# Local-attention stack: new slot order, V stationary, root applied last, band mask added by TensorE

## The edit

- The slot order on each engine is new. Probabilities times V comes one slot later (s-4) and first on TensorE; the exponential is the last instruction of ScalarE's slot.
- V is the stationary operand of that product (64 columns), and the transposed probabilities move (128 columns). The result comes out transposed, so the transposes of O and its scaling are gone. The probabilities are scaled instead, on GpSimd, before their transposes.
- The band mask is put into the score banks by two bf16 products of an identity with the mask; the scores accumulate on it. VectorE takes the negated maximum from PSUM. ScalarE reads PSUM in four exponentials (one per head) with the maximum as bias and their sums accumulated.
- VectorE does both halves of the rotation straight from the QK bank; GpSimd takes the root, adds the halves and multiplies by the root. The rotation tables are made once per layer.

```diff
 # TensorE, slot s
+i = s - 4
+    pe.wait_ge(pts_ready, i + 1); pe.wait_ge(v_ready, i + 1); pe.wait_ge(ots_ready, i)
+    for h in range(HG):
+        r0 = DH * (h % 2)
+        last = mm(bPVO[r0:r0 + DH, (h // 2) * P:(h // 2 + 1) * P], Vs[k % 4][:, h, :],
+                  PTs[k % 2][:, (h % 2) * 2 + h // 2, :], start=True, stop=True)
+i = s - 2
+    pe.wait_ge(qkt_ready, i + 1); pe.wait_ge(exp_ready, i)
+    for r in range(2):
+        mm(bSIM[:, r, 0:2 * P], ident_bf[:], band_bf[:].rearrange("p i j -> p (i j)"), start=True, stop=False,
+           skip_group_check=True)
+    for h in range(HG):
+        last = mm(bSIM[:, h % 2, ...], qkT[k % 2][r0:r0 + DH, h // 2, :],
+                  qkT[k % 2][r0:r0 + DH, 2 + h // 2, :], start=False, stop=h >= 2, skip_group_check=True)
...
-    pe.wait_ge(exp_ready, i + 1)
+    pe.wait_ge(pn_ready, i + 1)
-        last = nc.tensor.transpose(bPT[:, h * P:(h + 1) * P], pr[(k + 1) % 2][:, h, :], ident)
+        last = nc.tensor.transpose(bPT[:, h * P:(h + 1) * P], pn[(k + 1) % 2][:, h, :], ident)
...
-        last = mm(bPVO[:, h * 65:h * 65 + 65], PTs[(k + 1) % 2][:, (h % 2) * 2 + h // 2, :], V65[(k + 1) % 4][:, h, :],
-                  start=True, stop=True)
...
-        last = nc.tensor.transpose(bPVO[:, j * P:(j + 1) * P], O[(k + 1) % 2][:, j * P:(j + 1) * P], ident)
 # ScalarE: Gelu comes first in its slot (k = 0, 2, 4), the exponential last
-    act.wait_ge(sub_ready, i + 1)
-    fn(pr[k % 2][:], sc[k % 2][:], ACT.Exp).then_inc(exp_ready, 1)
+    act.wait_ge(mx_ready, i + 1)
+    for h in range(HG):
+        last = fn(pr[k % 2][:, h, :], bSIM[:, h // 2, (h % 2) * P:(h % 2 + 1) * P], ACT.Exp, bias=nmx[k % 2][:, h:h + 1],
+                  accum_out=psums[k % 2][:, h:h + 1])
+    last.then_inc(exp_ready, 1)
 # VectorE
-    V.tensor_tensor(masked[:]..., sims, band, ALU.add)
-    V.tensor_reduce(mx[:], masked[:], axis=AX_X, op=ALU.max)
-    V.tensor_tensor(O[(k + 1) % 2][:]..., pv[:, :, 0:DH], rec..., ALU.mult)
-    V.tensor_tensor(sc[k % 2][:], masked[:], mx..., ALU.subtract)
-    V.tensor_tensor(qn[:]..., bQK[:]..., rq..., ALU.mult)
-    V.tensor_tensor(u1[:]..., qn[:]..., tabA..., ALU.mult)
+    V.reciprocal(rec[(k + 1) % 2][:], psums[(k + 1) % 2][:]).then_inc(rec_ready, 1)
+    V.tensor_reduce(nmx[k % 2][:]..., sims, axis=AX_X, op=ALU.max, negate=True).then_inc(mx_ready, 1)
+    V.tensor_tensor(u1[:]..., bQK[:]..., tabA..., ALU.mult)
+    V.tensor_tensor(u2[:]..., bQK[:]...[:, :, ::-1, :], tabB[:]..., ALU.mult).then_inc(u12_ready, 1)
 # GpSimd
-    for a in range(2):
-        for lo, hi in ((0, DH // 2), (DH // 2, 0)):
-            last = T(dst[:, :, lo:lo + DH // 2], src[:, :, hi:hi + DH // 2], tabB[...], ALU.mult)
-    T(u[k % 2][:], u1[:], u2[:], ALU.add).then_inc(u_ready, 1)
+    T(pn[(k + 1) % 2][:], pr[(k + 1) % 2][:], rec[(k + 1) % 2]..., ALU.mult).then_inc(pn_ready, 1)
+    T(ua[:], u1[:], u2[:], ALU.add).then_inc(ua_ready, 1)
+    T(u[k % 2][:]..., ua[:]..., rq..., ALU.mult).then_inc(u_ready, 1)
```

More of the change, by code:

```diff
@@ L113, in program @@
         causal_bf = sb("causal_bf", [P, 4, P], BF16)
+        band_bf = sb("band_bf", [P, 2, P], BF16)
         row_scale = pack[:, C_ROWS:C_ROWS + 4]
@@ L123, in program @@
         m_rstd = sb("m_rstd", [P, 1])
-        qln = [sb(f"qln{i}", [P, D]) for i in range(2)]
-        cst = [sb(f"cst{i}", [P, D]) for i in range(2)]
+        qln = [arena[:, 8, i * D:(i + 1) * D] for i in range(2)]
+        cst = [arena[:, 8, (2 + i) * D:(3 + i) * D] for i in range(2)]
         V33 = [sb(f"V33_{i}", [P, MH, MD + 1]) for i in range(2)]
@@ L166, in program @@
         tabA = sb("tabA", [P, 2, DH])
-        tabB = sb("tabB", [P, 2, DH])
-        qn = half(0, 1)
+        tabB = sb("tabB", [P, 2 * HG, DH])
+        ua = half(0, 1)
         u1 = half(1, 0)
@@ L172, in program @@
         qkT = [half_by(3, i, 4) for i in range(2)]
-        masked = half_by(6, 0, HG)
-        mx = sb("mx", [P, HG])
-        sc = [half_by(4, i, HG) for i in range(2)]
+        masked = [half_by(6, i, HG) for i in range(2)]
+        nmx = [sb(f"nmx{i}", [P, HG]) for i in range(2)]
         pr = [half_by(5, i, HG) for i in range(2)]
+        psums = [sb(f"psums{i}", [P, HG]) for i in range(2)]
+        rec = [sb(f"rec{i}", [P, HG]) for i in range(2)]
+        pn = [half_by(4, i, HG) for i in range(2)]
         PTs = [sb(f"PTs{i}", [P, HG, P]) for i in range(2)]
[L178 to L181, removed]
+        Vs = [sb(f"Vs{i}", [P, HG, DH]) for i in range(4)]
+        OTs = [region(7, OC), region(8, OC)]
         xs = sb("xs", [P, 2, P])
@@ L210, in program @@
         out_done = sem("out_done")
-        qk_done, v_done, sim_done, pv_done, ot_done, pt_done, tr_done = [
-            sem(n) for n in ("qk_done", "v_done", "sim_done", "pv_done", "ot_done", "pt_done", "tr_done")]
+        qk_done, v_done, sim_done, pv_done, pt_done, tr_done = [
+            sem(n) for n in ("qk_done", "v_done", "sim_done", "pv_done", "pt_done", "tr_done")]
         wo_done, w1_done, w2_done, xt_done, sh_done, zt_done = [
@@ L254, in sweep @@
         def sweep(eng, body):
-            body(0)
+            body(0, fresh=True)
             body(1)
@@ L268, in sweep @@
                 body(n, split=False, refill=n == (L - 1) * NPAIR - 1)
-            with eng.Fori((L - 1) * NPAIR, NT) as n:
+            body((L - 1) * NPAIR, split=False, fresh=True)
+            with eng.Fori((L - 1) * NPAIR + 1, NT) as n:
                 body(n, split=False)
@@ L343, in body @@
                     g, second = k % GROUPS, k // GROUPS
+                    i = s - 4
+                    if live(i, TS):
+                        pe.wait_ge(pts_ready, i + 1)
+                        pe.wait_ge(v_ready, i + 1)
+                        if due(i):
+                            pe.wait_ge(ots_ready, i)
+                        for h in range(HG):
+                            r0 = DH * (h % 2)
+                            last = mm(bPVO[r0:r0 + DH, (h // 2) * P:(h // 2 + 1) * P], Vs[k % 4][:, h, :],
+                                      PTs[k % 2][:, (h % 2) * 2 + h // 2, :], start=True, stop=True)
+                        last.then_inc(pv_done, 1)
+                    i = s - 2
+                    if live(i, TS):
+                        pe.wait_ge(qkt_ready, i + 1)
+                        if due(i):
+                            pe.wait_ge(exp_ready, i)
+                        for r in range(2):
+                            mm(bSIM[:, r, 0:2 * P], ident_bf[:], band_bf[:].rearrange("p i j -> p (i j)"), start=True, stop=False,
+                               skip_group_check=True)
+                        for h in range(HG):
+                            r0 = DH * (h % 2)
+                            last = mm(bSIM[:, h % 2, (h // 2) * P:(h // 2 + 1) * P], qkT[k % 2][r0:r0 + DH, h // 2, :],
+                                      qkT[k % 2][r0:r0 + DH, 2 + h // 2, :], start=False, stop=h >= 2, skip_group_check=True)
+                        last.then_inc(sim_done, 1)
                     if live(s, TS):
@@ L409, in body @@
[L409 to L456, removed]
-                                      start=c == 0, stop=c == FC - 1)
-                        last.then_inc(w2_done, 1)
@@ L459, in body @@
-                    m, c1 = (n - 1, k - 6) if k >= 6 else (n - 2, k + 2)
-                    if k not in (4, 5) and live(m, NT):
+                            pe.wait_ge(pts_ready, i)
+                        if k in (2, 6):
+                            G = 2 * n + (1 if k == 2 else 2)
+                            if live(G, 2 * NT + 1):
+                                pe.wait_ge(xlo_ready, G + 1)
+                        elif k == 5:
+                            if due(n):
+                                pe.wait_ge(sh_ready, n)
+                        elif k == 7:
+                            if due(n):
+                                pe.wait_ge(z_ready, n)
@@ new lines, in body @@
+                        for h in range(HG):
+                            last = nc.tensor.transpose(bPT[:, h * P:(h + 1) * P], pn[(k + 1) % 2][:, h, :], ident)
+                        last.then_inc(pt_done, 1)
+                    i = s - 1
+                    if live(i, TS):
+                        pe.wait_ge(u_ready, i + 1)
+                        if due(i):
+                            pe.wait_ge(qkt_ready, i)
+                        for j in range(4):
+                            last = nc.tensor.transpose(bTR[:, j * P:(j + 1) * P], u[(k + 1) % 2][:, j * P:(j + 1) * P], ident)
+                        last.then_inc(tr_done, 1)
@@ L461, in body @@
+                    m, c1 = (n - 1, 0) if k == 7 else (n - 2, k + 1)
+                    if k not in (5, 6) and live(m, NT):
                         if c1 == 0:
@@ L473, in body @@
                         last.then_inc(w1_done, 1)
[L474 to L487 removed]
+                    G = 2 * n - 1 if k == 3 else 2 * n
@@ new lines, in body @@
+                    if k in (3, 7) and live(G, 2 * NT):
```

(218 more changed lines are left out.)

179 lines of the change are left out of this document (25 added, 154 removed).

## The computation

```python
def attn_layer(x, Wqkv, qs, ksc, Wo):
    q, k, v = heads(x @ Wqkv)
    q = l2norm(q) * qs
    k = l2norm(k) * ksc
    q = q * cos * scale + rotate_half(q) * sin * scale
    k = k * cos * inv + rotate_half(k) * sin * inv
    sim = einsum('bhwie,bhwje->bhwij', q, k) * QK_SCALE      # window 64, looks back one window
    sim = where(mask, -finfo.max, sim)
    out = einsum('bhwij,bhwje->bhwie', softmax(sim, -1), v)
    return out @ Wo

for i in range(6):
    x = attn_layer(shift_tokens(x), ...) + x
    x = ffn_layer(shift_tokens(x), ...) + x                  # a * gelu(gate) @ W2 + b2
```

## The kernel as it stood

| what | value |
|---|---|
| median of 3 runs | 3445.32 us |
| profiled execution, its span | 3447.22 us, 3445.5 us |
| mean granted TensorE clock | 0.967 |
| PE busy | 3327.5 us (97%) |
| DVE busy | 2697.4 us (78%) |
| POOL busy | 2199.9 us (64%) |
| ACT busy | 1636.5 us (47%) |
| window 1500 to 1840 us: PE busy, PEclk | 335.73 of 340 us, 1.00 |
| Wo product (L440) in the chain of waits, same slot of two pairs | starts at 1205.35 and 1270.06 us |

### Profiler output for the unedited kernel

The page is one execution under the profiler, slowest core; times in us unless marked ns, Lnnn a source line. Parts: engine busy times, 40 slices in busy tenths (PEclk is TensorE's granted clock), DMA queues, the critical chain, the costliest instruction groups (busy, mean ns, idle before and its releaser), DMA issues.

```text
span 3445.5 us, 70077 instructions
## 1 busy us (share of the span) xinstructions
PE 3327.5 (97%) x21202; PEld 2835.5 (82%) x21202; DVE 2697.4 (78%) x5847; ACT 1636.5 (47%) x3052; POOL 2199.9 (64%) x2727
## 2 busy tenths in 40 slices
PE   7996999999999999999999999999999999999997
PEld 6985788888888888888888888888888888888885
DVE  4657788888888888888888888888888887887884
ACT  3442444544544544544544454455445444444542
POOL 2326766666666667666667666667666667666661
PEclk8558999999999999999999999999999999999999
DMA  4113000002100002100003100003100002000000
GB/s 147 41 41 115 15 14 27 14 33 102 36 14 28 14 33 102 35 15 27 14 20 109 41 15 24 17 14 110 45 14 23 14 1 86 26 0 0 0 0 25
DMA packets 37323, 124.99 MB, mean 36 GB/s; under 512 B 5392, under 2 KB 13200, under 8 KB 36368
## 3 DMA queue, kind: packets, MB, share of 16 engines
q10 hardware_dynamic: 13824, 56.63, 4.5%
q0 software_dynamic: 6528, 37.75, 3.2%
q1 hardware_dynamic: 16784, 28.36, 2.6%
HBM read 82.88 MB, written 39.85 MB: 36 GB/s over the span
## 4 chain that ended last, share of the span: by engine, by line
PE 73%; DVE 12%; issue 8%; ACT 5%; DVEq 1%; POOL 0%; DMA 0%; ACTq 0%; SPq 0%; POOLq 0%
PE bY L471 11%; PE bQK L351 11%; PE bV L440 10%; PE bPVO L407 9%; PE bV L398 8%; PE bSIM L379 6%; PE bV L456 4%; PE bPT L370 3%; PE bTR L486 3%; DVE arena L817 2%; ACT L674 2%; PE bSIM L523 2%; DVE arena L811 2%; PE bPVO L478 1%; DVE arena L865 1%
## 5 line engine op out<-in xcount | busy, mean ns | idle before, releaser
L1070 POOL TENSOR_TENSOR arena<-arena,tabB 128x128 f32<-128x128 f32 x1536 | 855.6, 586 | 603.1 <-DVE arena L817 600.5
L1061 POOL TENSOR_TENSOR rq<-ss,neghalf 128x8 f32<-128x8 f32 x384 | 631.9, 1646 | 336.0 <-DVE ss L774 320.4
L351 PE MATMUL bQK<-Wqkv,xT 128*128 128x512 f32 x2304 | 637.4, 412 | 26.0 <-DVE arena L817 18.8
L616 ACT ACTIVATE arena<-bQK 128x512 f32<-128x512 f32 x384 | 229.3, 597 | 798.6 <-PE bQK L351 797.5
L471 PE MATMUL bY<-zT,W 128*128 128x256 f32 x2112 | 513.7, 384 | 5.9 <-DVE hT L876 3.9
L1077 POOL TENSOR_TENSOR arena<-arena 128x512 f32<-128x512 f32 x384 | 492.2, 1282 | 33.6 <-POOL arena L1070 7.0
L351 PEld LDWEIGHTS bQK<-Wqkv,xT 128*128 128x128 f32 x2304 | 405.8, 189 | 118.0 <-DVE arena L817 20.7
L770 DVE TENSOR_REDUCE ss_raw<-arena 128x8 f32<-128x512 f32 x384 | 262.1, 683 | 243.0 <-ACT arena L616 239.4
L471 PEld LDWEIGHTS bY<-zT,W 128*128 128x128 f32 x2112 | 386.4, 190 | 52.6 <-issue 8.1
L664 ACT ACTIVATE arena<-arena 128x512 f32<-128x512 f32 x384 | 242.1, 631 | 373.6 <-DVE arena L811 370.6
L407 PE MATMUL bPVO<-V,PTs 128*128 128x65 f32 x3072 | 393.4, 271 | 5.3 <-ACT PTs L633 2.0
(11 more groups left out here) (137 smaller groups left out, 5382.9 us busy)
## 6 DMA issues: line engine op xcount, KB each, us to landing
split_dram<-unit_split ACTq DMA_DIRECT2D x48, 768.0 KB, 3.3
Wqkv<-split_dram POOLq DMA_DIRECT2D x24, 1536.0 KB, 6.8
unit<-in_wqkv_dram ACTq DMA_DIRECT2D x48, 384.0 KB, 3.1
W<-in_w_dram SPq DMA_DIRECT2D x30, 256.0 KB, 2.8
Wo<-in_wo_dram SPq DMA_DIRECT2D x6, 1024.0 KB, 4.8
W<-in_w_dram SPq DMA_DIRECT2D x6, 768.0 KB, 4.3
out_dram<-y SPq DMA_DIRECT2D x4, 512.0 KB, 3.6
x<-in_x_dram SPq DMA_DIRECT2D x1, 1792.0 KB, 12.4
```

Source lines behind the costliest of these rows:

```text
L351: last = mm(bQK[:], xT[second][:, a, c, :], Wqkv[:, g * KC + c, w, 0:2 * GF], start=t == 0, stop=t == len(terms) - 1)
L1061: T(rq[:], ss[:], neghalf[:], ALU.pow).then_inc(rq_ready, 1)
L1070: last = T(dst[:, :, lo:lo + DH // 2], src[:, :, hi:hi + DH // 2], tabB[:, a:a + 1, lo:lo + DH // 2].broadcast_to([P, HG, DH // 2]), ALU.mult)
```

## A guess before measuring

TensorE was taken to bound the six layers. From 3445 us, 69 us of saved TensorE work came off and 19 us of new waiting went on, giving 3395 us, 8 times in 10 between 3280 and 3510 us.

## Measured

Run time went up by 0.95%.

After the change the kernel takes 3474.73 us (median of 4 runs, 3472.84 to 3476.81), against 3441.39 us for the kernel before in the same runs (3437.2 to 3448.37). The ratio is 1.0095, with a 95% interval of 1.0074 to 1.0116: slower by about 33 us. The profiled execution has a span of 3471.0 us and a mean granted clock of 0.971 (0.967 before).

The account below looks back on a forecast made before the run.

Parts of the forecast that it names:

- That TensorE bounds the kernel: In the six layers, TensorE was taken as the bound: busy 335.7 of a 340 us window, largest recorded wait totalling 2.6 us.
- relief of VectorE: VectorE (78% busy) loses over a third of its slot's work, but this was held to be off the path.
- What TensorE saves: Per slot: transposes of O 0.22 us off, V product 0.19 saved, mask products 0.23 added; net -0.18 us, -69 us overall.
- the price of the new wait: Next scores wait for the late exponentials after slots 0, 2 and 4: 0.3 to 1 us, net +0.4 us per pair, +19 us.
- What a relieved VectorE would give back: Delays that VectorE no longer causes, subtracted unpriced from the wait at the scores to reach about +0.4 us net per pair.
- The other side: Scores held up 0.8 us in three slots per pair, V product gains nothing: 119 us more, 3564 us; slower given 0.34.
- GpSimd's longer chain: Part of the strongest slower case: GpSimd's longer chain hides nothing of the 0.8 us hold-up at the scores; no separate size.

## Looking back

### Why the prediction was wrong

The forecast was 3395 us, faster by 50; measured were 3474.73 us, slower by 33. The main cause of the outcome is that the new exponentials read the scores in PSUM and so hold the score banks until ScalarE has evacuated the transposed probabilities, loaded the exponential's table (in the slots where Gelu ran) and run four exponentials: TensorE waited there 141 times, 140.7 us in all. With VectorE copying the scores out and the rest of the change kept, the kernel took 3330 us, and TensorE's idle time fell by 141.8 us, at a busy time that differs by 1.2 us.

- That TensorE bounds the kernel, and that relief of VectorE is worth little by itself: right in the main. VectorE lost 710 of its 2697 us of work, and the kernel still became slower. That is 26% of the whole; the forecast had put it at over a third of a slot's work.
- What TensorE saves, forecast at 0.18 us a slot (8 in a pair, 384 in all) or 69 us: right in direction. By the pieces of the chain of waits, the product with V fell from 0.84 to 0.59 us (0.19 us saved were forecast, 0.25 came), the mask cost 0.32 us (0.23 forecast) and the transposes of O gave 0.22 us: 0.15 us net a slot, 58 us. The recorded busy time fell by 100.4 us. The ends of matmuls are modelled, and which of the two is nearer stays open. The result fits the reason given, that the loading of 128 stationary columns had set the length of the old product with V: with 64 it got shorter, though 128 columns move in place of 65. The mask had been priced by its columns, as a sixth of the QK product; what makes it longer no run shows. With the mask handed back to VectorE, on top of the copy, the kernel took 3244 us.
- The step that failed is the price of the new wait: "about +0.4 us net per pair, +19 us". The wait for the exponentials alone was 2.9 us per pair (140.7 us in 48 pairs), and all idle time of TensorE together grew by 125.9 us, 2.6 us per pair. The mechanism, in slots 0, 2 and 4, had been named, and 0.3 to 1 us in three slots is 0.9 to 3 us a pair: the upper end came true. The price came out small for three reasons. Four exponentials were priced at 4 x 0.28 = 1.1 us from plain copies, where first start to last read took 1.50 us; each is followed by a read of its sum. What a relieved VectorE would give back was set off against the wait without a row that carries it. And nothing was put down for the transposes of the probabilities, which now wait for their scaling, 29.6 us or 0.6 us a pair.
- The relief of VectorE had rows in the profile of the kernel before, the waits of TensorE on the scores' operands, on the QK bank and on O:

```profile
PE bSIM L379 <- DVE arena L865: 25.7, 49, 0.8
PE bQK L351 <- DVE arena L817: 18.8, 47, 2.9
...
PE bPVO L478 <- DVE O L804: 8.1, 9, 1.7
```

They add up to 52.6 us, 1.1 us a pair. After the change 10.6 us of the first and 1.6 us of the second are left, so 40.4 us came back, 0.8 us a pair. The account then closes to 4 us: 140.7 + 29.6 - 40.4 = 129.9 us of new waiting, against 125.9 us of idle time.
- The other side was named with the right mechanism, 0.8 us in three slots of each pair, at 3564 us. It took away the gain of the product with V as well, and that was real, so the time came out 90 us lower. The measured time lies inside the range of 3280 to 3510 us, but it is slower where the forecast was faster.
- GpSimd's longer chain had been named on that other side. Its scaling of the probabilities is what the transposes wait for, 29.6 us with the whole change, but in 78 of the 79 waits the scaling had waited for VectorE's reciprocal, which stands behind other work in VectorE's order. With the mask and the copy on VectorE the waits grow to 59.1 us, of which some 20 us come from scalings that started as soon as GpSimd was free.

With a single exponential in place of the four, its sums left out, the kernel took 3351 us; with Gelu replaced by Identity, which leaves the gate linear and needs no table load in the layers, it took 3310 us. The copy, the single exponential and the missing loads each take away all or most of the wait at the scores: of the 140.7 us none, 20.2 and 2.1 us are left.

The Trainium skill, page "ScalarE: Activation LUTs", section "What ACT_TABLE_LOAD costs", gives 1283 ns for a load and some 1380 ns more for a drain at every switch to a different set. The trace agrees with the load, 1.28 us, and shows no such drain here: in the kernel after the change an evacuation ends at 1210.99, and the first exponential behind the load starts at 1212.30, 1.31 us later.

The Trainium skill, page "TensorE: Matmul & The Clock Gate", section "LDWEIGHTS (loading the stationary operand)", says that a weight load's time goes by the number of its columns. The trace agrees in direction: with 64 stationary columns in place of 128 the mean load record of the product with V fell from 191 to 136 ns, though not to half. Columns alone do not give the length of a record, since the loads of 128 columns for the transposes took 141 ns in the kernel before.

```profile
L407 PEld LDWEIGHTS bPVO<-V,PTs 128*128 128x128 f32 x3072 | 374.1, 191 | 15.8 <-ACT PTs L633 15.0
...
L354 PEld LDWEIGHTS bPVO<-PTs,Vs 128*64 128x64 f32 x3072 | 159.8, 136 | 95.7 <-issue 87.6 <-ACT PTs L669 2.4
```

### What to carry to other kernels

Letting an engine read a PSUM bank directly saves a copy, but the bank is then free only when that engine is done; count the whole chain ahead of its last read, table loads included, against the work that TensorE has in between. Here a copy of 0.68 us in each slot, on an engine with time to spare, was worth 145 us. The copy, in the kernel that has it:

```profile
L803 DVE COPY arena<-bSIM 128x512 f32<-128x512 f32 x384 | 261.3, 680 | 115.7 <-PE bSIM L367 114.7 <-issue 0.8
```

In a slot where Gelu had run, ScalarE stood idle for 2.08 us shortly before it loaded the exponential's table; whether the load could be put there no run tried. When a list shows a wait for one engine, look at what that engine had waited for: here GpSimd was named, and VectorE's order was the cause. When a sum sets a relief against a new wait, the relief needs a row of its own, and the wait is best worked out from the start times of both engines in the shortest slots, not from an average.

### What the runs showed of the hardware that was not expected

- An exponential of 128 columns with a bias and a sum from PSUM takes 369 ns and is followed by a read of the accumulator of 210 ns; starts are some 0.34 us apart. Four took 1.50 us where one of 512 columns with a bias and no sum took 0.68 us (the mean of the kernel with one exponential).
- The same exponential out of SBUF took 390 ns, and its read 189 ns, in the kernel with the copy.
- On GpSimd a product of 512 columns with one operand broadcast over its inner dimension took 1.04 to 1.05 us, where the sum of two full operands took 1.26 us; the operation differs too, and no run separates the two:

```profile
L1061 POOL TENSOR_TENSOR arena<-arena 128x512 f32<-128x512 f32 x384 | 484.2, 1261 | 0.0
L1066 POOL TENSOR_TENSOR arena<-arena,rq 128x512 f32<-128x512 f32 x384 | 403.3, 1050 | 33.6 <-POOL arena L1061 6.8
```

- Reading the QK bank with the halves of each head swapped costs VectorE no more than reading it in order: 681 against 691 ns.
